# Attention and FP4 FFN in one software pipeline: three units less lag between projection and output, sums inverted within one unit, scores waiting per key tile, and an order of its own for the first eight tiles

### Which function is being tuned?

```python
def attention(tokens, qkv_w, qkv_b, out_w, out_b):
    q, k, v = heads(tokens @ qkv_w.T + qkv_b)
    q, k = rotate(q), rotate(k)                    # rotary position tables
    q = q / maximum(norm(q), 1e-12)
    k = k / maximum(norm(k), 1e-12)
    attn = softmax(einsum('bhqd,bhkd->bhqk', q, k) * 16 ** -0.5)
    return merge(attn @ v) @ out_w.T + out_b

def ffn(x, w_gate, w_up, w_down):                  # inner width 704
    # every operand is quantized to FP4 and back in blocks of 16
    h = silu(fp4_linear(x, w_gate)) * fp4_linear(x, w_up)
    return fp4_linear(h, w_down)

x = layernorm(x + attention(x, ...))
x = layernorm(x + ffn(x, ...))
```

### What was edited?

The lag of attention goes from 9 to 8 and that of the division from 15 to 12, so the loop has 81 steps in place of 84. The output copy, its store, the load of the sums, their inversion and the store of the inverses are all done in the step after the attention step. With lag 8 the last key tile of a sequence is transposed in the step whose scores read it: a score waits for its own key tile, and the copy of the values is split in two, seven tiles and the last. In the first eight steps each engine has an order of its own: normalising and the parts come one step later (lag 2), VectorE instead of GpSimd adds the rotated halves, and the inverse norms have two buffers. The initial DMAs are split over two queues, and the engines wait for what they need instead of for all constants. The weights for the down projection come first. The order of the calls inside a step changes on every engine.

```diff
-    ATTN = KB + 1
-    C0 = ATTN + QT + 2
+    ATTN = KB
+    C0 = ATTN + QT
     C1, CQ, C2, C3, C4 = (C0 + k for k in (1, 2, 3, 4, 5))
-    W_FIRST = ATTN
-    EARLY = ATTN - 1
+    W_PLAN = {ATTN: [None, 0]} | {ATTN + k: [2 * k - 1, 2 * k] for k in range(1, W_TILES // 2 + 1)}
...
-        rnorm = sb("rnorm", [P, 2 * H])
+        rnorm = sb("rnorm", [P, 2, 2 * H])
...
+        def rotate(eng, t):
+            wait(eng, "rot_c", "rot_c", t)
+            wait(eng, "rot_s", "rot_s", t)
+            eng.tensor_tensor(rot_c[:], rot_c[:], rot_s[:], ALU.add).then_inc(S["rot"], 1)
...
# SyncE
-            sp.dma_start(wqkv_in, qkv_wT.rearrange("(c p) n -> p c n", p=P)).then_inc(d_wqkv, 16)
-            for dst, src in ((qkvb[:], qkv_b.partition_broadcast(P)),
-                             (cosb[:], rope_cos.rearrange("(t p) d -> p t d", p=P)),
-                             (sinb[:], rope_sin.rearrange("(t p) d -> p t d", p=P)),
-                             (ident[:], identity), (wout[:], out_wT.rearrange("(c p) n -> p c n", p=P)),
+            sp.dma_start(wqkv_in[:, 0, :], qkv_wT[0:P, :]).then_inc(d_wqkv, 16)
+            sp.dma_start(sinb[:], rope_sin.rearrange("p (t d) -> p t d", t=KB)).then_inc(d_table, 16)
+            for dst, src in ((ident[:], identity), (wout[:], out_wT.rearrange("(c p) n -> p c n", p=P)),
                              (outb[:], out_b.partition_broadcast(P))):
...
             for u in range(STEPS):
-                a = item(u, ATTN + 3)
+                a = item(u, ATTN + 1)
                 if a is not None:
-                    wait(sp, "vec_sums", "recip", a)
-                    sp.dma_start(sums_rows(rS, a, 1, 0), sums[:, a % 2, :]).then_inc(d_rsum[a % 2], 16)
-                a = item(u, ATTN + 2)
-                if a is not None:
+                    wait(sp, "act_post", "osb", a)
+                    sp.dma_start(oS[row:row + P, col:col + NQ], osb[:]).then_inc(d_osb, 16)
                     sp.wait_ge(d_osb, 16 * (a + 1))
                     sp.dma_start(sums[:, a % 2, :], sums_rows(oS, a, 2 * HD, HD)).then_inc(d_sums[a % 2], 16)
...
+                if a is not None:
+                    wait(sp, "vec_sums", "recip", a)
+                    sp.dma_start(sums_rows(rS, a, 1, 0), sums[:, a % 2, :]).then_inc(d_rsum[a % 2], 16)
+                for t in (u - 2, u - 1):
+                    if (u < ATTN and t == u - 2) or (u > ATTN and t == u - 1) or u == ATTN:
+                        transpose(t)
...
# TensorE
-            pe.wait_ge(d_const, 16 * N_CONST)
-            pe.wait_ge(su_vec, 2)
+            pe.wait_ge(su_vec, 3)
             def score(a, j):
                 if j == 0:
                     for t in (2, 1):
-                        pe.wait_ge(*kT_landed((a // KB + 1) * KB - t))
                         pe.wait_ge(*qT_landed((a // GROUPS + 1) * QT - t))
+                if a % KB == 0:
+                    pe.wait_ge(*kT_landed(a + j))
...
             def output(a, j):
                 if j == 0:
-                    wait(pe, "pool_vst", "v", a)
+                    wait(pe, "pool_vh", "v", a)
                     wait(pe, "act_post", "osb", a - 1)
+                if j == KB - 1:
+                    wait(pe, "pool_vt", "v", a)
...
                     if m == 2:
                         down(t3, 0)
+                        attention_projection(t1)
                         qk_projection(ta, t3)
-                        attention_projection(t1)
...
                     if m == 3:
                         down(t3, 1)
+                        v_projection(ta)
                         x_transposes(tq)
-                        v_projection(ta)
                         down(t3, 2)
...
# ScalarE
+                if u < ATTN:
                     x_high(ta)
+                    qk_high(item(u, 2))
+                    square(ta)
+                    continue
+                if u == ATTN:
+                    qk_high(item(u, 2))
                 exps(a, 0)
                 attention_sums(ap)
                 exps(a, 1)
+                tanh(t2, 0)
                 h_high(t3, 0)
-                tanh(t2, 0)
...
                 exps(a, 3)
+                tanh(t2, 1)
+                qk_high(tb)
+                exps(a, 4)
                 h_high(t3, 1)
-                tanh(t2, 1)
-                exps(a, 4)
-                qk_high(tb)
                 exps(a, 5)
...
                 exps(a, 7)
                 xq_high(tq)
+                square(ta)
...
# VectorE
-                if u < EARLY:
+                if u < ATTN:
+                    normalise(before)            # before = item(u, 2)
                     rotate_sine(tb)
+                    split_x(ta)
+                    if before is not None:
+                        low_parts(dve, before)
                     if tb is not None:
                         rotate_cosine(dve, tb)
+                        rotate(dve, tb)
                     add_v_bias(tb)
-                    split_x(ta)
                     add_qk_bias(ta)
                     squared_norms(ta)
-                    normalise(tb)
-                    if tb is not None:
-                        low_parts(dve, tb)
                     continue
...
-                quantize_x1(tq, 5)
-                invert_sums(a)
-                quantize_x1(tq, 6)
-                split_x(ta)
+                split_x(ta)
+                quantize_x1(tq, 5, 6)
...
                 normalise(tb)
+                if u == ATTN:
+                    low_parts(dve, tb)
+                gated(t2, 1, 0)
+                gated(t2, 1, 1)
+                invert_sums(a)
+                weight_quantize(weights[1], *range(5))
+                quantize_h(t2, 0, 1)
                 quantize_x1(tq, 7)
-                gated(t2, 1, 0)
+                quantize_h(t2, 2, 3)
                 hqT_parts(t3, 1)
-                gated(t2, 1, 1)
-                quantize_h(t2, 0, 1, 2, 3, 4)
+                quantize_h(t2, 4)
...
# GpSimd
             for u in range(STEPS):
-                if u < EARLY:
-                    rotate(tb)
+                if u < ATTN:
                     inverse_norms(ta)
+                    stack_values(av, 0, KB - 1, "pool_vh")
                     continue
-                if tb is not None:
+                if u > ATTN and tb is not None:
                     rotate_cosine(pool, tb)
-                if u > EARLY:
                     inverse_norms(tb)
-                rotate(tb)
+                    rotate(pool, tb)
+                    low_parts(pool, tb)
                 inverse_deviation(t4, *second, 0)
-                bias_x(t1)
-                if tb is not None:
-                    low_parts(pool, tb)
                 inverse_deviation(t4, *second, 1)
-                stack_values(av)
+                stack_values(av, 0, KB - 1, "pool_vh")
                 inverse_deviation(t1, *first, 0)
                 inverse_deviation(t1, *first, 1)
+                stack_values(a, KB - 1, 1, "pool_vt")
+                bias_x(tx)
```

More of the change, by code:

```diff
@@ L25, in attention_and_fp4_ffn @@
     D, TOKENS = xT.shape
[L26 to L27 removed]
+    HD = 16
+    SEQ = rope_cos.shape[1] // HD * P
     H = D // HD
@@ L222, in low_parts @@
         def low_parts(eng, t):
-            for which, slots in enumerate((slice(2, 4), slice(0, 4, 3))):
+            for which, slots in ((1, slice(0, 4, 3)), (0, slice(2, 4))):
                 heads = slice(which * H, (which + 1) * H)
@@ L235, in rotate_cosine @@
             wait(eng, "act_qk", "hi", t - 1)
-            wait(eng, "lo", "lo_k", t - 1)
+            wait(eng, "lo", "lo_q", t - 1)
             table = cosb[:, t % KB:t % KB + 1, :].broadcast_to([P, 2 * H, HD])
@@ L265, in load_x, with transpose @@
                 sp.dma_start(xT_s[:], xT[:, t * P:(t + 1) * P].rearrange("(c p) n -> p c n", p=P)).then_inc(d_xT, 16)
+            def transpose(t):
+                if not 0 <= t < TILES:
+                    return
+                flat = qk16[:, t % 2, 0:2 * K_BASE]
+                wait(sp, "act_qk", "hi", t)
+                wait(sp, "lo", "lo_k", t)
+                if t % KB == 0:
+                    wait(sp, "pe_sc", f"s{KB - 1}1", (t // KB - 1) * KB - 1)
+                sp.dma_start_transpose(k_columns(t), flat[:, K_BASE:2 * K_BASE]).then_inc(kT_landed(t)[0], 16)
+                wait(sp, "lo", "lo_q", t)
+                if t % QT == 0:
+                    wait(sp, "pe_sc", f"s{KB - 1}1", (t // QT - 2) * GROUPS - 1)
+                sp.dma_start_transpose(q_columns(t), flat[:, 0:K_BASE]).then_inc(qT_landed(t)[0], 16)
@@ L267, in load_weight @@
             def load_weight(w):
-                if w >= W_TILES:
+                if w is None or w >= W_TILES:
                     return
-                if w - 2 >= GU_TILES:
-                    wait(sp, "pe_wd", "b", w - 2 - GU_TILES)
-                else:
-                    wait(sp, "pe_wg", "t", w - 2)
-                rows = gate_up_w[w * P:(w + 1) * P, :] if w < GU_TILES else \
```

(83 more changed lines are left out.)

143 lines of the change are left out of this document (63 added, 80 removed).

### What does the profiler show before the change?

How to read it: one execution, slowest core, us unless ns; L and a number is a source line. 1 busy time by engine, 2 the same in 40 slices (tenths; PEclk the granted TensorE clock), 3 DMA queues, 4 the chain that set the end, 5 groups by cost and what they waited for, 6 DMA issues and landing times.

```text
span 1648.0 us, 30177 instructions
## 1 busy us (share of the span) xinstructions
PE 1492.3 (91%) x10402; PEld 815.4 (49%) x10402; DVE 1129.6 (69%) x2767; ACT 1311.0 (80%) x1758; POOL 960.2 (58%) x754
## 2 busy tenths in 40 slices
PE   3468888999999999999999999999999999998665
PEld 2322223455555555555555555555555555555555
DVE  3445553877777777777777777777777766667886
ACT  1159989898998999989999899899998999994121
POOL 5766646666677666677666667766667721111210
PEclk9569989999999999999999999999999999999798
DMA  3332233222322222222322232322232211111100
GB/s 80 70 53 62 62 73 69 62 56 63 72 69 72 64 65 58 70 72 69 72 61 62 62 72 69 72 64 64 58 70 72 66 53 40 41 40 34 39 23 14
DMA packets 237016, 99.22 MB, mean 60 GB/s; under 512 B 160576, under 2 KB 228032, under 8 KB 236864
## 3 DMA queue, kind: packets, MB, share of 16 engines
q1 hardware_dynamic: 236864, 97.30, 24.5%
HBM read 38.01 MB, written 25.69 MB: 39 GB/s over the span
## 4 chain that ended last, share of the span: by engine, by line
PE 79%; ACT 8%; DVE 7%; issue 3%; POOL 1%; DMA 1%; SPq 0%; POOLq 0%; DVEq 0%; ACTq 0%
PE bank L386 32%; PE pv L378 26%; PE scores L366 15%; ACT prob L542 6%; PE bank L392 4%; PE bank L453 2%; DVE h_v L687 1%; DVE h_am L678 1%; ACT h_e L590 1%; ACT rot_s L557 1%; ACT qk L568 1%; DVE h L817 0%; DVE h_v L692 0%; DVE rot_c L754 0%; ACT h L583 0%
## 5 line engine op out<-in xcount | busy, mean ns | idle before, releaser
L542 ACT ACTIVATE prob<-scores 128x1024 f32<-128x1024 f32 x1024 | 991.2, 1026 | 120.5 <-PE scores L366 119.7
L378 PE MATMUL pv<-prob,vst 128*32 128x512 f32 x4096 | 496.9, 603 | 0.0
L987 POOL TENSOR_TENSOR rnorm<-ssqc,mhalf 128x32 f32<-128x32 f32 x64 | 362.2, 5660 | 5.3
L366 PE MATMUL scores<-qT,kT 64*128 64x512 f16 x2048 | 321.0, 384 | 42.8 <-ACT prob L542 36.7
L229 POOL TENSOR_TENSOR qk<-rot_c,qk 128x512 f16<-128x512 f32 x114 | 161.1, 1433 | 312.2 <-ACT qk L568 312.2
L366 PEld LDWEIGHTS scores<-qT,kT 64*128 64x128 f16 x2048 | 79.6, 93 | 335.4 <-ACT prob L542 270.3
L378 PEld LDWEIGHTS pv<-prob,vst 128*32 128x32 f32 x4096 | 107.4, 109 | 256.0 <-issue 253.5
L1011 POOL TENSOR_TENSOR ve<-mv,epsb 128x1 f32<-128x1 f32 x128 | 60.4, 472 | 284.6 <-DVE mv L787 201.2
L386 PE MATMUL bank<-wgu_hi,xqT_hi 128*128 128x352 f32 x512 | 195.2, 381 | 29.1 <-DVE xqT_lo L809 27.0
L817 DVE SCALAR_TENSOR_TENSOR h<-h,bank 128x352 f32<-128x352 f32 x128 | 66.7, 521 | 180.4 <-ACT h L583 180.2
L386 PE MATMUL bank<-wgu_hi,xqT_lo 128*128 128x352 f32 x512 | 169.9, 332 | 0.0
(11 more groups left out here) (84 smaller groups left out, 2606.5 us busy)
## 6 DMA issues: line engine op xcount, KB each, us to landing
attn_outT<-osb SPq DMA_DIRECT2D x64, 256.0 KB, 2.2
xT_s<-in_xT SPq DMA_DIRECT2D x64, 128.0 KB, 2.2
oraw<-attn_outT SPq DMA_DIRECT2D x128, 64.0 KB
osum<-inverse_sums SPq DMA_DIRECT2D x128, 64.0 KB
xb<-in_x SPq DMA_DIRECT2D x64, 128.0 KB, 2.2
out<-y SPq DMA_DIRECT2D x64, 128.0 KB, 2.0
h<-in_gate_up_w SPq DMA_DIRECT2D x11, 128.0 KB, 2.1
kT<-qk SPq DMA_TRANSPOSE x64, 3.2
```

The costliest lines, as they stand in the source:

```text
L366: last = pe.matmul(scores[:, p, ab, :], kT[rows, k_pair + p, j * P:(j + 1) * P], qT[rows, q_pair + p, :], start=True, stop=True, tile_posi ...
L378: last = pe.matmul(pv[r:r + 2 * HD, :], vst[:, a % 2, j, hh, :], prob[:, (a * KB + j) % 3, hh, :], start=j == 0, stop=j == KB - 1, tile_po ...
L542: act.activation(prob[:, (a * KB + j) % 3, 2 * p:2 * p + 2, :], scores[:, p, :, :], ACT.Exp, scale=SM_SCALE).then_inc(S["act_exp"], 1)
L987: pool.tensor_tensor(rnorm[:], ssqc[:], mhalf[:].broadcast_to([P, 2 * H]), ALU.pow)\
```

### How long did it take before?

| | before |
|---|---|
| median of three runs | 1650.05 us |
| lowest, highest | 1649.03, 1650.11 us |
| the profiled execution's own time, its span | 1649.78 us, 1648.0 us |
| PE busy | 1492.3 us (91%) |
| ACT busy | 1311.0 us (80%) |
| DVE busy | 1129.6 us (69%) |
| POOL busy | 960.2 us (58%) |
| chain that ended last, by engine | PE 79%, ACT 8%, DVE 7%, issue 3% |

### What was expected?

TensorE was taken as the bound in the middle, with shorter ends and some work moved in: 1650 - 31.6 (tail) - 20 (front) + 8 (middle) + 3 (stalls) = 1609.4, so 1610 us, range 1597 to 1627.

### Did it help?

Change in run time: -0.22%.

| | before | after |
|---|---|---|
| median | 1649.44 us (15 runs) | 1646.67 us (15 runs) |
| lowest, highest | 1648.10, 1652.93 us | 1642.19, 1648.62 us |
| ratio after to before | | 0.9978, 95% interval 0.9970 to 0.9987 |
| the profiled execution's own time, its span | 1649.78 us, 1648.0 us | 1645.55 us, 1643.8 us |
| PE, ACT, DVE, POOL busy | 1492.3, 1311.0, 1129.6, 960.2 us | 1510.0, 1321.9, 1206.1, 929.9 us |

The change gives about 3 us where 40 had been forecast. To see where the rest went, the span is cut at the copies of attention's output (`osb`), of which each attention step makes one. Number 0 is the first unit's copy, number 63 the last one's.

The account below looks back on a forecast made before the run.

Parts of the forecast that it names:

- The tail: Behind the middle, FFN units follow at about 15.8 us; two units leave, so 2 x 15.8 = 31.6 us less.
- The front: Before the first scores: one unit leaves; first scores at about 82 us instead of 102.47, 20 us less.
- the constants: At the start: the wait for all constants, until 10.96, ends perhaps 3 us sooner.
- the first tile's power: In the front: the first tile no longer holds up the second through the 5.70 us power.
- the rotation: In the front: the rotation costs VectorE 0.7 us a tile, but ScalarE's 1.07 us copy is overlapped.
- Both ends together: Front and tail: 20 us less before the first scores and 31.6 us less behind the middle.
- The middle: FFN work of two tiles and one tile's projections move in: 2 to 4 us for each of three units, together 8.
- I allow 3 us for stalls in all: Whole kernel: 3 us added for stalls, named with the last key tile arriving in the unit that uses it.
- The full units: In the middle TensorE is the bound, busy 39.72 of 40 us late in it; a unit takes 22.2 us.
- The early units: TensorE busy only 48.49 of 60 us, units about 20 us; three grow to 22.2 us, together 8 us.
- Slower by an in-unit round trip of the sums: Sums block VectorE, late key tile TensorE; some 60 full units grow 1 us each, about 1666 us; slower 0.04.
- The late key tile: Each sequence's last key tile arrives in the unit using it, awaited only by its own score; stalls 3 us in all.

### Why the forecast of 1610 us was wrong

The kernel went from 1649.44 to 1646.67 us, a ratio of 0.9978 (0.9970 to 0.9987). The forecast was 1610 us with a range of 1597 to 1627. The direction was right and the size was not. The main cause: the shorter pipeline did save 51.4 us at its two ends, and the middle grew by 47.2 us where 11 had been allowed. Of these 47.2 us, 32.5 hang on the order of calls that came with the change and not on the shorter lag. With the same 81 steps, ScalarE's copy of q and k put back behind its fifth exponential, and SyncE's loads of attention output and inverses moved ahead of its second weight load and transposes (at the start of a sequence, behind the transposes), the middle took 1388.0 instead of 1420.5 us and the kernel 1616.71 us, 30.0 us less. Neither order alone gave this: with ScalarE's alone the kernel took 1716.5 us, with SyncE's alone 1649.47 us.

- **The tail, 31.6 us less by two steps of 15.8 us.** Right in kind and a little small. From the last copy of attention's output to the end it took 112.5 instead of 149.9 us, 37.4 us less. Two steps went, and the remaining ones are shorter: by VectorE's gated products the last six took 14.7 us each instead of 15.5. Why was not followed up.
- **The front, first scores at 82 us instead of 102.47, 20 us less.** They ran at 86.36 us, 16.1 us less, and the first copy of the output came 14.0 us sooner. All of it came from starting one tile earlier with only the needed key tile awaited. The tiles themselves gained nothing: the first projection of q and k began at 12.02 us instead of 11.53 (3 us sooner had been put down for the constants), the third at 30.33 instead of 30.90 (it had stood behind the first tile's power) and the eighth at 81.10 instead of 80.79. A tile takes 10.15 us in the new order against 9.98 before, where the sum of single rows had suggested slightly less. VectorE gained the rotation (0.69 us) and lost only part of its wait for ScalarE's copy (0.22 us instead of 1.12).
- **Both ends together, 51.6 us less.** Measured were 51.4 us. That is luck: the tail gave 5.8 us more than forecast and the front 6.0 us less, by the first copy of the output.
- **The middle, 8 us for work that moves in.** For the work itself this was of the right size. The three units into which it moved (copies 6 to 9) took 67.2 instead of 60.4 us, 6.8 us more.
- **"I allow 3 us for stalls in all", with a full unit staying at 22.2 us.** This step failed. The middle grew by 47.2 us instead of 8 + 3. Of that, 19.5 us came in 46 full units (22.72 instead of 22.31 us for most), 27.0 us in the nine early ones and 0.7 us in the last. The sum had no term for the new order of calls.
- **The full units.** I had read that TensorE is the bound and taken its time for fixed. It stayed 99.8% busy and still got slower. The 0.41 us hang on ScalarE's order: in two kernels that both had SyncE's loads moved ahead and differed in ScalarE's order alone, the unit took 22.72 and 22.29 us. Of the 0.41 us, 0.26 us are a late release of a bank: moving VectorE's low parts of h ahead of two quantizing steps gave 22.46 us (though every third or fourth unit then took some 0.6 us more, and the 46 full units gained 4.8 us in all), and taking away the output projection that covers the wait (TensorE's order of before) gave 23.58 us. In the trace the other 0.15 us is a score that took 0.78 instead of 0.61 us; it was not isolated in a run of its own. SyncE's order alone left the unit at 22.72 us.
- **The early units.** 6.8 of the 27.0 us are the work that moved in. For most of the other 20.2 us there are two causes. In front of its fifth exponential ScalarE waited for VectorE's normalising, which stood behind the weight work: with SyncE's loads moved ahead in both, putting ScalarE's order back took the first four units from 86.8 to 78.8 us (76.4 before the change). And the change had put SyncE's loads behind the second weight load. The two weight loads with the wait between them held the queue for 9.73 us in one unit, and VectorE waited 16.1 us in three units for the inverses: with the loads moved ahead, two units took 47.1 instead of 54.6 us. In these two the granted clock was 0.93 instead of 0.81 and 0.88, so the 7.5 us may be in part the clock's.
- **Slower by an in-unit round trip of the sums, 1666 us.** The named way was real and its place was wrong. VectorE never stood idle for the sums that it inverts. What was closed into one unit was a longer loop: ScalarE's copy of q and k, GpSimd's low parts, SyncE's transposes, the loads queued behind them, VectorE's division, the next unit's v bias, and TensorE's transposes of h. The change as made just fits that loop, at 22.72 us, by moving the copy of q and k forward. With ScalarE's order put back alone the loop became the bound at 24.0 us a unit and the kernel took 1716.5 us. With SyncE's loads ahead of the transposes as well, the loop was cut and the kernel took 1620.69 us.
- **The late key tile.** It cost the change itself next to nothing: TensorE waited 1.1 us for one in the whole trace, and the full units at the start of a sequence took 22.7 to 23.0 us. Such units lost 0.2 to 1.3 us when the transposes stood behind the loads, and 1.2 to 3.3 us when ScalarE's copy came later as well. Putting the transposes first again in these units took 4.0 us off the median (1620.69 to 1616.71 us), but most of the loss moved to the unit behind, and part of the gain lies in a unit that the edit does not touch.

What stays open: in the kernel of 1616.71 us the middle is still 14.7 us longer than before the change. 10.1 us of that lie in six slower units, each just behind the start of a sequence.

Two of my own first explanations also fell. That ScalarE's order could simply be put back predicted 1621 to 1629 us, and 1716.5 us was measured: the order did cost the steady time, but without it the loop through SyncE's queue was the bound. That SyncE's order alone would give 8 to 12 us held for two units and not for the whole: 1649.47 us.

The Trainium skill, "PSUM — Partial Sum Buffer", section "Engine vs sequencer instructions", says that the queues of ScalarE, VectorE and GpSimdE are strict FIFO. The trace agrees: in the kernel of 1716.5 us VectorE ran nothing in the 4.16 us in which the division waited, and the next unit's v bias, seven instructions behind it, ran at 655.12 us, 4.1 us after the division.

### What carries over to other kernels?

When a pipeline is shortened, list for each in-order queue, the DMA queue among them, what now stands behind a wait in the same step, and follow the loop through all engines: its length must be under the unit's period. A DMA that something needs soon should not stand behind one whose own condition comes late. And where an engine is 99.8% busy in both kernels, compare the period of a unit, block by block, before calling its time fixed.

### What did the runs show of the hardware?

VectorE's multiply `x_v<-x_v,x_sc` (128x256, both inputs in SBUF) took 417 ns before and 1347 ns in the full units after the change, with nothing in it changed. In one unit after the change it began at 671.28 us and took 1.39 us, and GpSimd's two low-part operations ran from 670.07 to 672.39 us; its work was over 0.3 us after theirs:

```profile
670.07 2.32 POOL L229 TENSOR_TENSOR qk<-rot_c,qk 128x512 f16<-128x512 f32 x2 [2.87 <-ACT qk L583]
```

In the kernel of 1616.71 us, with ScalarE's copy of q and k behind the fifth exponential again, GpSimd's low parts ran later, the same multiply took 418 ns, and a multiply of the h path took the stretch instead. These are the groups of VectorE: before, after (660.86 to 1184 us), and in the kernel of 1616.71 us (613.28 to 1109.71 us; line numbers are its own):

```profile
L695 DVE TENSOR_TENSOR x_v<-x_v,x_sc 128x256 f32<-128x256 f32 x20 | 8.3, 417 | 0.0
```

```profile
L713 DVE TENSOR_TENSOR x_v<-x_v,x_sc 128x256 f32<-128x256 f32 x23 | 31.0, 1347 | 0.0
L705 DVE TENSOR_TENSOR h_v<-h,h_am 128x704 f32<-128x704 f32 x23 | 25.7, 1116 | 0.0
```

```profile
L712 DVE TENSOR_TENSOR h_v<-h,h_am 128x704 f32<-128x704 f32 x22 | 36.7, 1668 | 0.0
L720 DVE TENSOR_TENSOR x_v<-x_v,x_sc 128x256 f32<-128x256 f32 x22 | 9.2, 418 | 0.0
```

VectorE's busy time grew by 76.5 us over the kernel (1129.6 to 1206.1 us). The stretched multiply stood ahead of the low parts of h, so it may have had a hand in the late bank; that was not measured by itself. The Trainium skill, "SBUF — State Buffer", section "SBUF: two separate sides", says that a VectorE operation with two SBUF inputs and a GpSimd operation that reads SBUF take a shared port pair by an exclusive lock, and that the one that comes second blocks. The trace agrees: the multiply of two SBUF inputs, which began while GpSimd's low parts ran, took 0.93 us more on average than before, and 418 ns where it ran ahead of GpSimd's low parts.
